# Later decay setup, another order at the seam, both bank pairs in the drain, and an expert norm split over two engines

**Profiler page.** How to read it: one execution, slowest core, us unless ns; L and a number is a source line. 1 busy time by engine, 2 the same in 40 slices (tenths; PEclk the granted TensorE clock), 3 DMA queues, 4 the chain that set the end, 5 groups by cost and what they waited for, 6 DMA issues and landing times. The chain is left out here.

```text
span 1098.7 us, 26792 instructions
## 1 busy us (share of the span) xinstructions
PE 901.3 (82%) x8603; PEld 665.1 (61%) x8603; DVE 778.2 (71%) x1930; ACT 655.8 (60%) x1326; POOL 623.4 (57%) x921
## 2 busy tenths in 40 slices
PE   5798999999946883788888888799999999955984
PEld 3565666666626782566666566566666666634883
DVE  4787888888844885455555655478888888843886
ACT  2587888888824441344343444498888888832552
POOL 4144756657552665366666667326657566562665
PEclk9998999999967997799999999599999999966998
DMA  9985980000007772000000000000000000006781
GB/s 301 411 309 74 400 353 19 14 14 19 17 34 225 221 213 81 11 1 1 0 0 0 0 0 1 1 1 12 11 19 19 10 19 14 16 20 189 210 240 54
DMA packets 41557, 97.69 MB, mean 89 GB/s; under 512 B 5224, under 2 KB 24958, under 8 KB 36876
## 3 DMA queue, kind: packets, MB, share of 16 engines
q1 hardware_dynamic: 35980, 84.16, 23.7%
q0 software_dynamic: 5504, 12.63, 3.2%
HBM read 44.68 MB, written 53.13 MB: 89 GB/s over the span
## 5 line engine op out<-in xcount | busy, mean ns | idle before, releaser
L1215 DVE TENSOR_REDUCE mx<-duo 128x4 fp32r<-128x1024 f32 x256 | 312.3, 1220 | 75.5 <-PE duo L524 70.7
L947 ACT ACTIVATE probs<-duo 128x1024 f32<-128x1024 f32 x256 | 263.4, 1029 | 58.2 <-PE duo L530 55.1
L524 PE MATMUL duo<-stacks 32*128 32x256 f32 x1024 | 133.3, 338 | 35.2 <-DVE mx L1215 29.6
L577 PE MATMUL duo<-probs,v_st 128*32 128x256 f32 x2048 | 142.4, 397 | 0.0
L530 PE MATMUL duo<-q_st,stacks 32*128 32x256 f32 x1024 | 131.3, 335 | 4.7 <-ACT probs L947 4.7
L1418 DVE TENSOR_TENSOR ret<-duo,dm 128x768 f32<-128x768 f32 x64 | 61.2, 956 | 103.8 <-PE duo L766 99.9
L524 PEld LDWEIGHTS duo<-stacks 32*128 32x128 f32 x1024 | 80.5, 191 | 70.4 <-issue 40.9
L1571 POOL TENSOR_TENSOR a_ln<-mv_ln,eps_ln 128x2 f32<-128x2 f32 x32 | 6.3, 197 | 154.5 <-DVE mv_ln L1182 154.5
L517 PE MATMUL duo<-qk_hi,sel_r 128*128 128x256 f32 x256 | 82.9, 344 | 7.4 <-DVE qk_lo L1204 7.4
L658 PE MATMUL duo<-w,probs 128*128 x608 | 76.6, 279 | 7.7 <-issue 4.3
L530 PEld LDWEIGHTS duo<-q_st,stacks 32*128 32x128 f32 x1024 | 78.0, 188 | 6.1 <-issue 3.2
(11 more groups left out here) (209 smaller groups left out, 2453.8 us busy)
## 6 DMA issues: line engine op xcount, KB each, us to landing
x_sorted<-ret SPq DMA_DIRECT2D x2, 17476.0 KB, 53.4
wbuf<-w_pack SPq DMA_DIRECT2D x38, 512.0 KB, 3.4
ret<-x_sorted SPq DMA_DIRECT2D x22, 257.0 KB, 3.8
stacks<-x_sorted SPq DMA_DIRECT2D x12, 257.0 KB, 4.1
wside<-w_pack SPq DMA_DIRECT2D x38, 66.0 KB, 3.7
w_pack<-wbuf SPq DMA_DIRECT2D x2, 1024.0 KB, 8.1
decay_rows<-prow SPq DMA_DIRECT2D x1, 1536.0 KB
probs<-x_sorted SPq DMA_DIRECT2D x4, 257.0 KB, 3.7
```

Source lines behind the costliest of these rows:

```text
L524: return pe.matmul(score_bank[h % 2][:, t * SEQ:(t + 1) * SEQ], q_st[r:r + 32, g, t * P:(t + 1) * P], k_st[r:r + 32, g, :], start=True, st ...
L577: last = pe.matmul(pv_bank[32 * j:32 * j + 32, cols], v_st[:, t, h, :], probs[:, h % RING, t, :], start=(t == 0), stop=(t == TT - 1))
L947: act.activation(probs[:, h % RING:h % RING + 2, :, :], prob_duo[:].rearrange("p (n t q) -> p n t q", n=2, t=TT), ACT.Exp, scale=SCALE).th ...
L1215: dve.tensor_reduce(rows, score_duo[:].rearrange("p (n t k) -> p n t k", n=2, t=TT), AX.X, ALU.max, negate=True).then_inc(max_done, 1)
```

**Starting point.**

| what | value |
|---|---|
| median of 3 executions | 1092.86 us (1092.46 to 1098.92) |
| profiled execution | 1100.55 us, span 1098.7 us |
| busy, whole span | TensorE 901.3, VectorE 778.2, ScalarE 655.8, GpSimd 623.4 us |
| expert stretch, 1060 to 1080 us | TensorE 17.89, VectorE 17.75, ScalarE 10.71, GpSimd 13.51 us busy |
| second drain, 980 to 995 us | TensorE 1.76, VectorE 7.57, ScalarE 0.00 us busy, granted clock 0.50 |
| seam, 690 to 700 us | TensorE 8.02 us busy, granted clock 0.52 |

**Task.**

```python
x = x + 0.5 * ffn(layernorm(x))
x = x + retention(layernorm(x))       # 8 heads, decay mask, group norm, gate, projection
x = x + 0.5 * ffn(layernorm(x))

def ffn(src):                         # 16 heads of 8
    q, k, v = src @ Wq + bq, src @ Wk + bk, src @ Wv + bv
    attn = softmax(q @ k.T * 8 ** -0.5) @ v @ Wo + bo
    x = layer_norm(src + attn) * ln1_g + ln1_b
    expert = floor(x @ router_w + router_b) mod 4
    h = relu(x @ W1[expert] + b1[expert])          # 128 -> 512
    y = h @ W2[expert] + b2[expert]                # 512 -> 128
    return layer_norm(x + y) * ln2_g + ln2_b
```

**Patch.** In each expert tile ScalarE computes `z * unit + drop`, with the two factors made by VectorE, which then multiplies by gamma and adds the residual with one 256-wide operation each; before, VectorE did four 128-wide ones. In the first drain iteration the shifted scores of the last batch alternate between both bank pairs. The last batch's first norm is applied by VectorE, where GpSimd did it before. SyncE reads the first tile's numbers ahead of its wait for the sorted rows. Batches 2 and 3 of the input are loaded early and on their own; all parts of `later_setup` but the first two run one iteration later. The slots of retention and attention are ordered otherwise at the seam, on TensorE, ScalarE and VectorE.

```diff
+            sp.dma_start(xs[:, 2:4], xv[:, 2:4]).then_inc(ld_xs, 16)
             sp.dma_start(stage[:, 2048:4096].rearrange("p (e n) -> p e n", e=NE), A["W1"].rearrange("e d n -> d e n")).then_inc(ld_e, 16)
             sp.dma_start(w2[:].rearrange("p (e c) n -> p e c n", e=NE), A["W2"].rearrange("e (c p) n -> p e c n", p=P)).then_inc(ld_e, 16)
-            sp.dma_start(xs[:, 2:BATCH], xv[:, 2:BATCH]).then_inc(ld_xs, 16)
+            sp.dma_start(xs[:, 4:BATCH], xv[:, 4:BATCH]).then_inc(ld_xr, 16)
...
                 sp.wait_ge(tiles_ready, (ph + 1) * TILE_STEPS)
+                row, e = row_of(0), expert_of(0)
                 sp.wait_ge(sorted_out, (ph + 1) * 16 * BATCH * TT)
-                load_x(0)
-                load_w(0)
+                load_x(0, row)
+                load_w(0, e)
...
+            def shifted_part(b, h, t, banks):
...
-                return pe.matmul(prob_bank[h % 2][:, t * SEQ:(t + 1) * SEQ], k_st[r:r + 32, g, t * P:(t + 1) * P],
+                return pe.matmul(banks[h % 2][:, t * SEQ:(t + 1) * SEQ], k_st[r:r + 32, g, t * P:(t + 1) * P],
                                  q2_st[r:r + 32, g, :], start=True, stop=True)
 
...
+                    if turned == 1:
+                        pe.wait_ge(max_done, (b2 + 1) * (NH // 2))
+                    wait(pe, exp_done, b2 * (NH // 2) + h2 // 2 - (1 if turned else 0))
+                banks = score_bank if turned is not None and turned % 2 else prob_bank
...
-                            last = shifted_part(b2, h2 + n, t)
+                            last = shifted_part(b2, h2 + n, t, banks)
...
-                            score_burst(i, 2 * p, bs, hs, live(i, base), live(bs, base))
+                            score_burst(i, 2 * p, bs, hs, live(i, base), live(bs, base), p if drained(i, base) else None)
...
             retain(BATCH, slots(2, 3))
-            attend(BATCH, slots(1, 1))
-            retain(BATCH, slots(4, 7))
-            attend(BATCH, slots(2, 4))
-            retain(BATCH + 1)
+            attend(BATCH, slots(1, 2))
+            retain(BATCH, slots(4, 4))
+            attend(BATCH, slots(3, 3))
+            retain(BATCH, slots(5, 7))
+            retain(BATCH + 1, slots(0, 4))
+            attend(BATCH, slots(4, 4))
+            retain(BATCH + 1, slots(5, 7))
             attend(BATCH, slots(5, 7))
...
-            def exp(b, h):
+            def exp(b, h, turned=None):
...
-                act.activation(probs[:, h % RING:h % RING + 2, :, :], prob_duo[:].rearrange("p (n t q) -> p n t q", n=2, t=TT),
+                duo_now = score_duo if turned is not None and turned % 2 else prob_duo
+                act.activation(probs[:, h % RING:h % RING + 2, :, :], duo_now[:].rearrange("p (n t q) -> p n t q", n=2, t=TT),
                                ACT.Exp, scale=SCALE).then_inc(exp_done, 1)
...
+                def normal(k):
+                    n = first + k
+                    act.wait_ge(ln2, n * 8 + 8)
+                    wait(act, yo_ready, n - 1)
+                    for t in range(TT):
+                        last = act.activation(zn[:, n % 2, t, :], z[:, n % 3, t, :], ACT.Identity, bias=drop[:, n % 2, t:t + 1], scale=unit[:, n % 2, t:t + 1])
+                    last.then_inc(zn_ready, 1)
...
+                    if k >= 2:
+                        normal(k - 2)
...
-                            exp(bs, hs)
+                            exp(bs, hs, p if drained(i, base) else None)
...
+            act.preload_act_table_set("natural_log_exp_and_others")
...
             retain(BATCH, slots(3, 4))
-            act.preload_act_table_set("natural_log_exp_and_others")
-            attend(BATCH, slots(1, 1))
+            attend(BATCH, slots(1, 2))
             retain(BATCH, slots(5, 7))
-            attend(BATCH, slots(2, 4))
+            attend(BATCH, slots(3, 3))
             retain(BATCH + 1)
+            attend(BATCH, slots(4, 4))
             attend(BATCH, slots(5, 7))
...
-                    dve.scalar_tensor_tensor(s["rstd"][:], s["c"][:], 1.5, s["seed"][:], ALU.add, ALU.mult).then_inc(done, 1)
+                    dve.scalar_tensor_tensor(unit[:, b % 2, :], s["c"][:], 1.5, s["seed"][:], ALU.add, ALU.mult).then_inc(done, 1)
+                elif part == 3:
+                    dve.scalar_tensor_tensor(drop[:, b % 2, :], s["mv"][:, :, 0], -1.0, unit[:, b % 2, :], ALU.mult, ALU.mult).then_inc(done, 1)
...
+            def last_x1(b, base):
+
+                s = ln_scratch["ln1"]
+                dve.wait_ge(ln1, b * 8 + 4)
+                for t in range(TT):
+                    dve.scalar_tensor_tensor(n1[:, t, :], y1[:, t, :], s["mv"][:, t, 0:1], g1_b, ALU.subtract, ALU.mult).then_inc(last_scaled, 1)
+                dve.wait_ge(ln1, b * 8 + 8)
+                for t in range(TT):
+                    dve.wait_ge(last_scaled, 2 * (b // BATCH) + t + 1)
+                    dve.scalar_tensor_tensor(x1_all[:, b - base, t, :], n1[:, t, :], s["rstd"][:, t:t + 1], b1_b, ALU.mult, ALU.add).then_inc(x1_ready, 1)
 
...
+                def moments(k):
+                    n = first + k
+                    for part in range(4):
+                        layer_norm_end(n, "ln2", part)
 
                 def finish(k):
                     n = first + k
-                    s = ln_scratch["ln2"]
-                    for part in range(3):
-                        layer_norm_end(n, "ln2", part)
-                    dve.wait_ge(ln2, n * 9 + 7)
-                    for t in range(TT):
-                        dve.scalar_tensor_tensor(zn[:, n % 2, t, :], z[:, n % 3, t, :], s["mv"][:, t, 0:1], g2_b, ALU.subtract, ALU.mult).then_inc(ln2, 1)
+                    dve.wait_ge(zn_ready, n + 1)
+                    dve.tensor_tensor(zn[:, n % 2], zn[:, n % 2], g2_b.unsqueeze(1).to_broadcast([P, TT, P]), ALU.mult).then_inc(zg_ready, 1)
                     wait(dve, yo_out[n % 3], 32 * (n // 3))
-                    for t in range(TT):
-                        dve.wait_ge(ln2, n * 9 + 8 + t)
-                        dve.scalar_tensor_tensor(yo[:, n % 3, t, :], zn[:, n % 2, t, :], s["rstd"][:, t:t + 1], xt[n % XT_RING][:, t, DM:2 * DM],
-                                                 ALU.mult, ALU.add).then_inc(yo_ready, 1)
+                    dve.wait_ge(zg_ready, n + 1)
+                    dve.tensor_tensor(yo[:, n % 3], zn[:, n % 2], xt[n % XT_RING][:, :, DM:2 * DM], ALU.add).then_inc(yo_ready, 1)
 
                 for k in range(-1, TILES + 2):
                     if k + 1 < TILES:
                         split_x(k + 1)
+                    if 2 <= k < TILES + 2:
+                        moments(k - 2)
+                    if 1 <= k <= TILES:
+                        add_ffn(k - 1)
                     if k >= 2:
                         finish(k - 2)
-                    if 1 <= k <= TILES:
-                        add_ffn(k - 1)
...
+                            if is_last(i - 2, base):
+                                last_x1(i - 2, base)
...
-                        if isinstance(i, int) and i == 0 and 1 <= p:
-                            later_setup(2 * p - 2)
-                            later_setup(2 * p - 1)
+                        if isinstance(i, int) and i == 0 and p == 1:
+                            later_setup(0)
+                            later_setup(1)
                         if isinstance(i, int) and i == 1 and p in (1, 2):
                             (pack_hi, pack_lo)[p - 1](1)
+                        if isinstance(i, int) and i == 1 and 1 <= p <= 6:
+                            later_setup(2 * p)
+                            later_setup(2 * p + 1)
...
             retain(BATCH - 1, slots(7, 7))
-            attend(BATCH, slots(1, 1))
             retain(BATCH, slots(0, 4))
-            attend(BATCH, slots(2, 2))
+            attend(BATCH, slots(1, 2))
+            retain(BATCH, slots(7, 7))
+            attend(BATCH, slots(3, 3))
             retain(BATCH, slots(5, 6))
-            attend(BATCH, slots(3, 3))
-            retain(BATCH, slots(7, 7))
             attend(BATCH, slots(4, 4))
...
+                    if is_last(i - 2, base):
+                        own_row(i - 2, base)
+                        rstd(i - 2, "ln1", 3)
+                    elif live(i - 2, base):
```

More of the change, by code:

```diff
@@ L215, in build @@
         xb = probs_flat[:, 3072:3840].rearrange("p (n t d) -> p n t d", n=3, t=TT)
-        z, zn, zg, yo = token_bufs[:, 0:3], token_bufs[:, 3:5], token_bufs[:, 5], token_bufs[:, 6:9]
+        z, zn, yo = token_bufs[:, 0:3], token_bufs[:, 3:5], token_bufs[:, 6:9]
         x_hi = sb("x_hi", [P, 2, SEQ], FP32R)
@@ L274, in build @@
         blank = ret_flat[:, 0:8 * ROW]
+        drop = sb("drop", [P, 2, TT])
+        unit = sb("unit", [P, 2, TT])
         six_r = sb("six_r", [P, TT, 6])
@@ L286, in build @@
         pv_bank, bank_a, bank_b, bank_c = bank[4], bank[5], bank[6], bank[7]
-        ld_x, ld_xs, ld_b, ld_a, ld_c = sem("ld_x"), sem("ld_xs"), sem("ld_b"), sem("ld_a"), sem("ld_c")
```

(69 more changed lines are left out.)

**Predicted.** It took TensorE and VectorE to limit the expert tiles together, with other limits elsewhere. Expert tiles 10, drains 8, early reads 1.5 and setup 3 us sum to 22.5: 1092.9 to 1070.4, say 1070 us, range 1056 to 1083.

**After the run.** Run time went down by 2.8%.

The changed kernel takes 1063.91 us (median of 4 executions, 1062.71 to 1071.67) against 1095.89 us (4 executions, 1092.46 to 1100.28) of the kernel before. The ratio is 0.9722, with a 95% interval from 0.9668 to 0.9776: faster by 2.2 to 3.3%. The profiled execution took 1071.67 us and is the slowest of the four; the two traces differ by 28.8 us, the two medians by 32.0 us.

What follows compares the result with a forecast made beforehand.

Steps and rivals of the forecast that it cites:

- 10 us in the expert tiles: Expert stages: VectorE is relieved, TensorE stays the limit; 0.25 us a tile over 38 tiles, 10 us.
- 8 us in the two drains: Drains: exponentials stop waiting for one bank pair, VectorE stops waiting for GpSimd's last normalisation; 8 us over both.
- 1.5 us by reading tile numbers early: Before the expert tiles: reading row and expert number ahead of the wait saves about 0.7 us twice, 1.5 us.
- 3 us in the setup: Setup: first row stores wait 3.44 us for the zero fill sharing DMA with decay loads, now later; 3 us.
- nothing at the seam: Seam, TensorE at half clock between 690 and 710 us: new order may give or cost 1 to 3 us; counted nothing.
- 2 us and 2 us, twice: Each drain: 2 us from exponentials freed of one bank pair, 2 us from VectorE doing the last normalisation.
- TensorE is left as the limit, at about 4.0 us a tile, 0.25 us won on each of 38: Expert tiles, about 4.5 us each: TensorE and VectorE limit together; relieving VectorE leaves TensorE at about 4.0 us.
- at most 1.0 us: Expert tiles: VectorE's two new wide operations and one small one, judged by the 395 ns subtraction, replace 1.9 us.
- The strongest way to the other side: Expert tiles: VectorE-ScalarE hand-over adds about 0.4 us each, losing 15 us against 12 won; 1096 us, no separate chance.

**Why the time fell by 2.8%, and where the prediction was right or wrong.**

The prediction said 1070 us, from 1056 to 1083, by a sum of 22.5 us: 10 us in the expert tiles, 8 us in the two drains, 1.5 us by reading tile numbers early, 3 us in the setup, nothing at the seam. The kernel took 1063.9 us against 1095.9 us (ratio 0.9722, 0.9668 to 0.9776). The direction was right and the time lay within the range, but the gain was larger than counted: 32.0 us between the medians, 28.8 us between the two traces. Of the terms, the drains' was little more than half of what came, the setup's rested on a wait that was not there, the experts' on a limit that was not the only one, and the seam's was left at nothing. That the setup was counted too high and the drains and the seam too low partly cancelled, which is luck.

**The main cause is the two drains: 15.65 of the 28.8 us between the two traces** (75.02 us before, 59.37 after). Three parts make it up. Put in alone, the alternation between both bank pairs takes 3.9 and 4.9 us off the drains (ratio 0.9903, 0.9874 to 0.9933, for the whole kernel). The last batch's norm on VectorE, alone, shortens its own part of the chain by 2.8 us in each (ratio 0.9945, 0.9917 to 0.9974). The way from the last row store to the first tile falls from 7.05 to 6.02 us and from 6.77 to 6.13 us with the early reads of the first tile's numbers. These were not tried alone; without them that way takes 6.55 to 7.52 us in six kernels, with them 6.02 to 6.42 us in two. Together: 8.8 + 5.6 + 1.7 = 16.1 us, where 15.65 was measured.

**The prediction's "2 us and 2 us, twice" was the step that was mis-sized, and the clock is the term it lacked.** It counted 2 us in each drain for the second bank pair and 2 us for the last norm. For the first it read the exponentials' wait of 2.8 us as all that one bank pair costs. The direct gain was as counted: the last exponential ends 1.9 and 2.2 us earlier. But the gaps had a second price. With one pair TensorE, in the first drain, stood idle for 0.57 and 1.11 us ahead of the last two bursts, was busy 1.04 of 2 us, and its granted clock then fell from 1.00 to 0.50 (2.4 to 1.2 GHz), with the last value multiplications, the transposes and the output projection still to come, all on the chain. The last sixteen value multiplications took 1.94 us and the eight transposes 1.97, where they take 1.07 and 1.09 at full clock. Eight multiplications that nobody reads, put into those gaps with the bank pair left as it was, held the clock and shortened the drains by 2.7 and 3.5 us (one execution). From the last exponential to the end of the last batch's mean and variance there are 9.25 and 9.94 us before, 7.17 us on both pairs and 6.84 us with those multiplications. So the clock is worth some 2 to 3 us per drain, as much as the wait. The Trainium skill, page "TensorE: Matmul & The Clock Gate", section "A second HAM failure mode: psum-queue depth-cycling", tells of a bf16 kernel in which frequent short idles between groups of matmuls make the clock swing between its two levels; this fp32 trace agrees in that the clock fell behind the gaps above. It is a risk rather than a rule. Counted from the start of the last maximum, the clock fell after 7.9 to 10.2 us in seven of eight drains with gaps, in four kernels, and after 17.4 us in the eighth; on both pairs it fell after 13.0 to 17.0 us, in six drains of three kernels. The last mean and variance ended after 18.4 to 20.1 us in those seven, after 16.7 us in the eighth, and after 15.2 us in all six on both pairs. What sets the moment of the fall beyond the gaps stays open.

The last norm was also counted a little low, at 2 us: 2.3 us came from the norm (4.5 to 2.2 us) and 0.5 us from a shorter way through the routing behind it.

**The expert tiles: 9.3 us where 10 were counted, but not as argued.** The step "TensorE is left as the limit, at about 4.0 us a tile, 0.25 us won on each of 38" failed in its reason. A tile took 4.0 and 4.2 us on average in the two phases, where it took 4.2 and 4.3 before, but TensorE was not what alone held it there. Between first and last tile 4.3 and 1.7 us were won; 3.4 us came behind the last tiles (1.5 and 1.9). Only the 4.3 us and the 1.9 us at the end exceed what the same stages differ by in kernels that leave the expert part alone. After the change TensorE waits for tile loads (4.5 and 3.8 us in 66 us, 0.4 us before), and most tiles of the first phase take between 2.9 and 4.8 us. TensorE is busy 62.4 of the 72.1 us of that phase's tiles. With a 0.50 us operation more on GpSimd per tile, a tile took 0.22 us more (one execution). So GpSimd's work is in part on the path that sets the pace; that the loads which wait for it are the link is argued from these waits and was not tried by itself. The bound "at most 1.0 us" for VectorE's new work, read from the 395 ns of another 128x256 operation, was wrong as well: the new ones took 503 and 680 ns, 1.36 us with the small one. With the expert part alone the same stages gain 5.1 us in the trace (ratio 0.9917, 0.9884 to 0.995), 4.2 us less than in the whole change. The clock goes with the difference: in the two tile stretches TensorE was at half clock for 10.5 and 14.7 us with that part alone, for 4.6 and 11.7 us in the whole change, and the stretches were 3.1 and 1.4 us longer. That this is the whole reason was not tried.

ScalarE's two operations took 491 ns each and stayed off the limit: it waited 3.4 us in 66 us for the factors. The strongest way to the other side was a wait of about 0.4 us in every tile for the hand-over to ScalarE and back. Ahead of its multiplication by gamma, which waits for ScalarE, VectorE stood idle for 1.9 us in all 38 tiles together, so that wait did not come. By the Trainium skill, page "ScalarE: Activation LUTs", section "What ACT_TABLE_LOAD costs", such an operation with two per-partition operands comes to an estimate of 186 + 2 x 93 + 0.833 x 128 = 479 ns; the trace has 491.

**The setup: 1.45 us where 3 were counted, and the wait it rested on was not there.** 1.45 us is less than six kernels with the old setup differ by up to that event (296.4 to 299.2 us), so a gain is not shown. The claim was that the first row stores no longer wait for the zero fill, once the decay loads come later. The fill had landed at 77.6 us, and GpSimd had passed its wait for it by 93.7 us, before the gap of 3.44 us began. With the change the fill lands at 76.3 us, and the gap is still 3.09 us. What moved was work of VectorE: the second batch begins 6.1 us earlier (43.27 to 37.16 us), and 4.3 us are given back in it, where VectorE is now busy 9.47 of 10 us and TensorE's clock is at half for 10.2 us. What fills the gap ahead of the first row store stays open.

**The seam: counted as nothing, measured 2.9 us**, with 0.7 us lost ahead of it. The order of slots alone gives the same 25.5 us from batch 16 to 17 (28.4 us in all five kernels with the old order). For the whole kernel its ratio is 0.9963 (0.993 to 0.9996). In the trace of that kernel 0.5 us are lost shortly ahead of the seam, and 3.1 us more long ahead of it, in code that is the same. Most of the gain goes with the clock: 17 us at half speed in place of 23.9.

The four parts tried alone add up to 0.97 + 0.55 + 0.83 + 0.37 = 2.7%, and the whole change gives 2.8%. Each of them has an interval of some 0.3% to either side, so the sum does not show what the two parts not tried, the early reads and the setup, are worth.

**What to carry to other kernels.**

Where TensorE feeds another engine through one buffer and waits in short gaps, a second buffer is worth the gaps and also what the clock does to the chain behind them (here 1.9 and 2.2 us for the gaps, 2.1 and 2.8 us for the chain); look at the granted clock and at the duration of identical matmuls just after the gaps. When a co-limiting engine is relieved, look for the third one before counting on the second: its waits for loads appear only once the first is out of the way. Cutting two traces at the same events, stage by stage, shows terms that are right in sum and wrong in place.

**What the runs showed that was not expected.**

- Eight unread multiplications made the kernel before faster: drains of 34.4 and 34.3 us in place of 37.2 and 37.9, since the granted clock held.
- The same drain code gave 37.9 us in the kernel before and 34.3 us in the kernel that differs from it by the seam's order, some 250 us earlier: the clock fell 17.4 us after the start of the last maximum in place of 7.9 us.
- A 128x256 addition on VectorE with both inputs in SBUF took 801 ns on average with `ret` as an input, 536 with `stacks` and 425 ns in the one instance with `probs`. Why was not tried.
- In the run with one more GpSimd operation per tile, the seam, some 270 us behind the tiles, took 20.4 us in place of 25.5, with 3.4 us at half clock in place of 17.
